# Two layers of attention and feed-forward on one core: token rows reach their expert slots by indirect DMA instead of by a one-hot matmul, and the shared network stands ahead of the experts

**Trace summary.** How to read it: one execution, slowest core, us unless ns; L and a number is a source line. 1 busy time by engine, 2 the same in 40 slices (tenths; PEclk the granted TensorE clock), 3 DMA queues, 4 the chain that set the end, 5 groups by cost and what they waited for, 6 DMA issues and landing times.

```text
span 583.3 us, 9841 instructions
## 1 busy us (share of the span) xinstructions
PE 481.6 (83%) x3261; PEld 319.4 (55%) x3268; DVE 362.9 (62%) x1107; ACT 270.2 (46%) x678; POOL 149.4 (26%) x225
## 2 busy tenths in 40 slices
PE   3797899987379999998635799999999978877885
PEld 2454566654237446754315567767767745654553
DVE  4799999998649602317209665365365386489772
ACT  2487788874326213221001556356356355244552
POOL 0000000011330009317750243243243243213121
PEclk9999999998879999998866999999999997998997
DMA  8990000000500508943480000000000000000000
GB/s 207 316 182 6 0 3 2 2 1 2 138 12 2 174 1 237 281 130 98 101 81 3 0 1 2 1 1 1 1 2 1 1 1 1 1 1 19 9 19 27
DMA packets 28369, 30.14 MB, mean 52 GB/s; under 512 B 4673, under 2 KB 26402, under 8 KB 28066
## 3 DMA queue, kind: packets, MB, share of 16 engines
q1 hardware_dynamic: 25554, 24.74, 15.5%
q0 software_dynamic: 1536, 4.20, 4.3%
q10 hardware_dynamic: 1232, 0.60, 0.4%
HBM read 26.38 MB, written 3.15 MB: 51 GB/s over the span
## 4 chain that ended last, share of the span: by engine, by line
PE 58%; DVE 19%; issue 11%; ACT 6%; POOL 3%; DMA 2%; ACTq 0%; DVEq 0%; POOLq 0%
PE bank L845 5%; PE bank L818 5%; PE bank L763 5%; PE bank L867 4%; PE bank L833 4%; PE bank L857 4%; PE bank L777 3%; DVE work L1416 3%; PE bank L588 3%; PE bank L935 3%; PE bank L599 2%; DVE work L1423 2%; PE bank L795 2%; ACT work L1202 2%; PE bank L608 2%
## 5 line engine op out<-in xcount | busy, mean ns | idle before, releaser
L1202 ACT ACTIVATE work<-bank,nmx 128x256 f32<-128x256 f32 x128 | 58.9, 472 | 57.2 <-DVE nmx L1661 57.1
L1905 POOL TENSOR_SCALAR work<-work,R 128x256 f32<-128x256 f32 x128 | 58.9, 478 | 94.1 <-DVE R L1673 94.1
L1416 DVE CUSTOM_DVE_ANT_0 work<-bank,Nw 128x256 f32<-128x256 f32 x128 | 46.5, 419 | 7.3 <-PE bank L574 7.2
L1661 DVE TENSOR_REDUCE nmx<-bank 128x2 f32<-128x512 f32 x64 | 41.2, 685 | 11.5 <-PE bank L845 11.3
L845 PE MATMUL bank<-work 64*128 64x256 f32 x256 | 44.2, 421 | 3.5 <-ACT work L1202 3.1
L857 PE MATMUL bank<-arena,kvb 128*64 128x256 f32 x256 | 36.2, 402 | 6.6 <-DVE arena L1652 6.6
L1058 ACT ACTIVATE bank<-bank 128x512 f32<-128x512 f32 x64 | 34.9, 595 | 10.3 <-PE bank L574 10.3
L1896 POOL DMA_INDIRECT arena<-eout,idx x32 | 31.4, 983 | 30.8 <-DMA eout<-work 21.5
L833 PE MATMUL bank<-ident,work 128*128 128x128 f32 x256 | 36.4, 289 | 2.4 <-POOL work L1905 2.4
L1423 DVE TENSOR_SCALAR work<-work,M 128x256 f32<-128x256 f32 x128 | 36.3, 346 | 0.0
L1065 ACT ACTIVATE work<-bank 128x512 f32<-128x512 f32 x64 | 34.8, 601 | 2.7 <-PE bank L588 2.7
(11 more groups left out here) (220 smaller groups left out, 967.5 us busy)
## 6 DMA issues: line engine op xcount, KB each, us to landing
work<-in_wg SPq DMA_DIRECT2D x16, 176.0 KB, 4.0
work<-in_wu SPq DMA_DIRECT2D x16, 176.0 KB, 4.4
work<-in_wd SPq DMA_DIRECT2D x16, 176.0 KB
arena<-in_wq SPq DMA_DIRECT2D x1, 2048.0 KB, 10.5
arena<-in_woT SPq DMA_DIRECT2D x1, 2048.0 KB, 17.4
eout<-work SPq DMA_DIRECT2D x16, 128.0 KB, 3.7
arena<-in_kcqT SPq DMA_DIRECT2D x1, 1536.0 KB, 20.6
arena<-in_w13T SPq DMA_DIRECT2D x1, 1408.0 KB, 8.1
```

The lines of the kernel that those rows point to most:

```text
L1202: act.activation(E2[:, j % 2, t, h, :], bank[h][:, t * S:(t + 1) * S], ACT.Exp, bias=nmx[:, j % 2, h, t:t + 1], accum_out=S2[:, j % 2, h, ...
L1416: dve.tensor_tensor_reduce(L[:, i % 4, t, :], bank[XB[i % 4]][:, t * S:(t + 1) * S], maskN[:, g, t, :], 1.0, -3.4e38, ALU.add, ALU.max, M[ ...
L1661: dve.tensor_reduce(nmx[:, j % 2, h, :], bank[h][:, :].rearrange("p (t s) -> p t s", t=TB), AX_X, ALU.max, negate=True).then_inc(mx_ready, 1)
L1905: pool.tensor_scalar(E2[:, j % 2, t, h, :], E2[:, j % 2, t, h, :], R2[:, j % 2, h, t:t + 1], 1.0, ALU.mult, ALU.mult).then_inc(en2_ready, 1)
```

**Old kernel.**

| What | Value |
|---|---|
| Measured time | 585.01 us (584.79 to 585.24) |
| The profiled execution: its own time, its span | 585.08 us, 583.3 us |
| Busy over the span | TensorE 481.6 us, VectorE 362.9, ScalarE 270.2, GpSimd 149.4 |
| Granted TensorE clock, mean; from 281 to 312 us | 0.94; 0.67 |
| The write of the gather indices (`idx`) | begins at 197.7 us, takes 180 ns |
| The load of `in_wq`, 2048 KB, from issue to landing | 10.5 us |
| A gather (arena<-eout), from issue to landing | 1.7 to 5.2 us, median 3.7 |
| One exponential pass of the latent attention (L1202) | 472 ns, four a head pair, and 202 ns for the read of each sum |
| A row maximum (L1661), two a head pair | 685 ns |

**Computes.**

```python
scores = jax.nn.softmax(x @ gate_w.T, axis=-1)
topk_w, topk_i = jax.lax.top_k(scores, K)                  # E, K, I = 16, 4, 176; IS = 352; CAP = 128
topk_w = topk_w / (topk_w.sum(-1, keepdims=True) + 1e-20)
...
buf = jnp.full((E, CAP + 1), T, dtype=jnp.int32).at[se, slot].set(tok)[:, :CAP]
wbuf = jnp.zeros((E, CAP + 1), x.dtype).at[se, slot].set(flat_w[order])[:, :CAP]
xg = xpad[buf]                                             # 128 slots for each expert, width 256
gact = jax.nn.silu(jnp.einsum('ech,ehi->eci', xg, w_gate))
mid = gact * jnp.einsum('ech,ehi->eci', xg, w_up)
eout = jnp.einsum('eci,eih->ech', mid, w_down) * wbuf[..., None]
y = jnp.zeros((T + 1, h), x.dtype).at[buf.reshape(-1)].add(eout.reshape(-1, h))[:T]
shared = jax.nn.silu(x @ sw_gate) * (x @ sw_up) @ sw_down
return (y + shared).reshape(b, s, h)
```

**Change tried.** The one-hot tiles and their matmuls go. VectorE computes a row number for each token and choice; GpSimd scatters the normalised rows with 32 indirect DMAs into a DRAM tensor, `xrows`, which was filled with zeros early; two DMAs of 8 experts each bring it back, and TensorE transposes the slots, two experts at a time. The shared network, all of it, comes between the folding of the weights and the experts. Of the 32 gathers, 16 (two batches) remain ahead of the latent attention, and 16 go into its loop, one for each head pair, with one addition on VectorE for each. The split of w2 moves into the expert loop. The latent attention has buffers of its own for the transposed weights (`ET2`, `cxT`), apart from the gather buffer.

```diff
+            sp.wait_ge(zero_ready, 2)
+            sp.dma_start(xrows[0:ZROW, :].rearrange("(e p) d -> p e d", p=P),
+                         xln[:, 0, :].unsqueeze(1).to_broadcast([P, E, D])).then_inc(st_z, 16)
...
-            sp.wait_ge(disp_mm, 8)
-            sp.dma_start(swg[:, :, :], a["swg"].rearrange("(k p) n -> p k n", p=P)).then_inc(ld_sh, 16)
-            sp.dma_start(swu[:, :, :], a["swu"].rearrange("(k p) n -> p k n", p=P)).then_inc(ld_sh, 16)
+            sp.wait_ge(st_rows, 16 * NT * TOPK)
+            for i in range(2):
+                sp.dma_start(slots[:, 8 * i:8 * i + 8, :],
+                             xrows[8 * i * CAP:(8 * i + 8) * CAP, :].rearrange("(e p) d -> p e d", p=P),
+                             ).then_inc(ld_slots[i], 16)
...
-            for g in range(4):
-                pe.wait_ge(disp_ready, (g + 1) * NT)
+            pe.wait_ge(ld_sh, 32)
+
+            def shared_in(c, i):
+                n = 3 * c + i
+                m = min(P, IS - i * P)
+                pe.wait_ge(shm_ready, max(n - 1, 0))
+                for wt, bk in ((swg, 0), (swu, 2)):
+                    for k in range(KT):
+                        mm = pe.matmul(bank[bk + n % 2][0:m, :], wt[:, k, i * P:i * P + m],
+                                       xlnT[:, k, c * 512:(c + 1) * 512], start=k == 0, stop=k == 1)
+                mm.then_inc(shg_mm, 1)
+
+            def shared_out(c):
+                pe.wait_ge(shm_ready, 3 * c + 3)
+                for t in range(4):
+                    pe.wait_ge(shd_add, max(c * 4 + t - 1, 0))
+                    for i in range(3):
+                        m = min(P, IS - i * P)
+                        mm = pe.matmul(bank[4 + t % 2][:, 0:D], smid[0:m, i, t * P:(t + 1) * P], swd[0:m, i, :],
+                                       start=i == 0, stop=i == 2)
+                    mm.then_inc(shd_mm, 1)
+
+            for i in range(3):
+                shared_in(0, i)
+            shared_out(0)
+            for i in range(3):
+                shared_in(1, i)
+            shared_out(1)
+
+            def slot_transposes(p):
+                pe.wait_ge(ld_slots[p // 4], 16)
+                if p >= 2:
+                    pe.wait_ge(slot_evac, p - 1)
                 for k in range(KT):
-                    pe.wait_ge(disp_evac, max(n - 1, 0))
-                    for t in range(NT):
-                        for i, part in enumerate((xhi, xlo)):
-                            mm = pe.matmul(bank[n % 2][:, :], part[:, t, k * P:(k + 1) * P],
-                                           disp[:, t, 4 * g:4 * g + 4, :].rearrange("p e s -> p (e s)"),
-                                           start=t == 0 and i == 0, stop=t == NT - 1 and i == 1)
-                    mm.then_inc(disp_mm, 1)
-                    n += 1
-            pe.wait_ge(disp_evac, 8)
+                    for i in range(2):
+                        c = (2 * k + i) * P
+                        mm = pe.transpose(bank[6 + p % 2][:, c:c + P], slots[:, 2 * p + i, k * P:(k + 1) * P], ident[:, :])
+                mm.then_inc(slot_mm, 1)
+
+            slot_transposes(0)
+            slot_transposes(1)
+            pe.wait_ge(shd_add, NT)
             for e in range(E + 2):
                 if e < E:
                     pe.wait_ge(ld_gu[e % NW], 32 * (e // NW + 1))
+                    pe.wait_ge(slot_evac, e // 2 + 1)
                     if e >= 2:
                         pe.wait_ge(exm_ready, e - 1 + 1)
                     for k in range(KT):
                         mm = pe.matmul(bank[e % 2][:, 0:2 * IE], xgT[:, k, e * CAP:(e + 1) * CAP],
                                        wgu[:, e % NW, k, :], start=k == 0, stop=k == 1)
                     mm.then_inc(exg_mm, 1)
+                    if e % 2 == 1 and e // 2 + 2 < E // 2:
+                        slot_transposes(e // 2 + 2)
                 if 1 <= e <= E:
                     g = (e - 1) % 2
...
-            link(dve.scalar_tensor_tensor(slotf[:, :, :], rank, NO_SLOT, keep[:, :, :], ALU.subtract, ALU.mult), base)
-            link(dve.tensor_scalar(slotv[:, :, :], slotf[:, :, :], NO_SLOT, None, ALU.add), base)
-            for g in range(4):
-                for t in range(NT):
-                    dve.tensor_tensor(disp[:, t, 4 * g:4 * g + 4, :],
-                                      iotah[:, :].unsqueeze(1).to_broadcast([P, 4, CAP]),
-                                      slotv[:, t, 4 * g:4 * g + 4].unsqueeze(2).to_broadcast([P, 4, CAP]),
-                                      ALU.is_equal).then_inc(disp_ready, 1)
-
             link(dve.tensor_tensor(key[:, :, :], rowof[:, :].unsqueeze(1).to_broadcast([P, NT, E]), rank,
                                    ALU.subtract), base)
             link(dve.tensor_tensor(key[:, :, :], key[:, :, :], keep[:, :, :], ALU.mult), base)
             for t in range(NT):
                 link(dve.max(keytop[:, t, :], key[:, t, :]), base)
+            link(dve.scalar_tensor_tensor(aside[:, :, :], keytop[:, :, 0:TOPK], 0.0, rowno[:, :, :], ALU.is_equal,
+                                          ALU.mult), base)
+            link(dve.scalar_tensor_tensor(aside[:, :, :], keytop[:, :, 0:TOPK], -1.0, aside[:, :, :], ALU.mult,
+                                          ALU.add), base)
+            dve.tensor_scalar(to_row[:, :, :], aside[:, :, :], float(ZROW), None, ALU.add).then_inc(idx_ready, 1)
             dve.tensor_scalar(idx[:, :, :], keytop[:, :, 0:TOPK], -1.0, float(ZROW), ALU.mult,
...
+                if e in (4, 6, 8, 10, 12, 14):
+                    dve.wait_ge(ld_w13, 16 * 4)
+                    split_w2((e - 4) // 2)
+            dve.engine_nop().then_inc(wsplit_ready, 1)
 
             def combine(t):
 
                 dve.wait_ge(g_ld[t], 16 * TOPK)
...
+            def merge(g, i):
+
+                t, k = g * TB + i // TOPK, i % TOPK
+                dve.wait_ge(g_ld[i], (16 * TOPK if i < 4 else 0) + 16 * (g - 1))
+                link(dve.scalar_tensor_tensor(X[:, t, :], gath[:, t * TOPK + k, :], wk[:, t, k:k + 1],
+                                              X[:, t, :], ALU.mult, ALU.add), base)
+
+            combine(0)
+            combine(1)
+            layernorm_stats(0, base, l2_veps)
+            att_ln_apply(0)
+            dve.wait_ge(shd_add, NT)
...
             att_keys(0)
             att_max(0, 0, first=True)
             att_inverse(0, 0, first=True)
+            combine(2)
             att_max(0, 1, first=True)
             att_inverse(0, 1, first=True)
-            base += steps[0]
-            ATT_STEPS = 4
+            combine(3)
             for b in range(B - 1):
-                base2 = b * ATT_STEPS + base
-                steps[0] = 0
                 for j in range(2, AH // 2):
                     att_back_evac(b, j - 2)
                     att_max(b, j)
                     att_context_evac(b, j - 2)
                     if j == 2:
-                        layernorm_stats(b + 1, base2, l2_veps)
+                        if b > 0:
+                            merge(b + 1, 7)
+                        layernorm_stats(b + 1, base, l2_veps)
                     if j == 3:
                         dve.wait_ge(l2_T_mm, b + 1)
                         att_ln_apply(b + 1)
                     att_inverse(b, j)
+                    if j > 2 and b + 2 < B:
+                        merge(b + 2, j - 3)
                 for j in range(2):
                     att_back_evac(b, j + 6)
                     att_max(b + 1, j)
                     att_context_evac(b, j + 6)
                     att_inverse(b + 1, j)
+                    if b + 2 < B:
+                        merge(b + 2, j + 5)
...
+            pool.wait_ge(idx_ready, 1)
+            pool.wait_ge(st_z, 32)
+            for t in range(NT):
+                for k in range(TOPK):
+                    pool.indirect_dma_start(out=xrows[:, :],
+                                            out_offset=bass.IndirectOffsetOnAxis(ap=to_row[:, t, k:k + 1], axis=0),
+                                            in_=xall[:, t, :], in_offset=None).then_inc(st_rows, 16)
...
+            def fetch(t, k, signal):
+                pool.indirect_dma_start(out=gath[:, t * TOPK + k, :], out_offset=None, in_=eout[:, :],
+                                        in_offset=bass.IndirectOffsetOnAxis(ap=idx[:, t, k:k + 1], axis=0),
+                                        ).then_inc(signal, 16)
+
+            def fetch_later(g, i):
+
+                if i < 4 or g > 2:
+                    pool.wait_ge(g_ld[i], (16 * TOPK if i < 4 else 0) + 16 * (g - 2))
+                fetch(g * TB + i // TOPK, i % TOPK, g_ld[i])
+
+            pool.wait_ge(idx_ready, 2)
             pool.wait_ge(st_eout[0], 16 * (E // 2) + 16)
             pool.wait_ge(st_eout[1], 16 * (E // 2) + 16)
-            pool.wait_ge(st_z, 16)
-            for t in range(NT):
-                if t == 6:
+            for t in range(4):
+                for k in range(TOPK):
```

(175 more changed lines are left out.)

9 lines of the change are left out of this document (removed).

**Outcome.** The edit cost 3.7% of the run time.

The changed kernel took 606.43 us (median of 10 runs, 603.3 to 610.1) against 584.9 us (10 runs, 580.7 to 586.68): 1.037 times as long, 95% interval 1.034 to 1.041. The forecast was 572 us. The profiled execution took 604.89 us, with a span of 603.1.

The account below looks back on a forecast made before the run. Two limits were seen before the attention: TensorE's one-hot matmuls, then GpSimd's gathers. First row maximum 23 us earlier, plus 3 and 8 given back in attention, minus 1: -13 us, giving 572 us, range 560 to 583.

Parts of the forecast that it names:

- TensorE has the shared network meanwhile, and is free at 227: Before the experts: the shared network's 96 matmuls run on TensorE during the scatters and reload, ending at 227 us.
- the scatters' own end: Before the experts: 32 scatters, if priced like gathers, end near 220 us and land near 223.
- 31 + 4: Shared network on TensorE: 31 us for 48 matmuls of 512 columns and 48 of 256, plus 4 us of fill.
- the 23 us that were forecast there: Ahead of the latent attention: its first row maximum comes near 304 us, 23 us earlier than 327.8.
- The price of a scatter: On GpSimd: a scatter costs what a gather does, about 1.27 us apiece.
- experts with the slot transposes inside: Experts begin near 230 us and carry 4 us of transposes, so the first gather starts near 273.
- from the first gather to the first row maximum: Ahead of attention: twelve gathers and the root 16 us, then norm, transposes and eight queries at a low clock 14.
- The one-hot matmuls' 27.8 us: Between folded weights and attention: the one-hot matmuls on TensorE, 27.8 us from 191.7, are the first limit.
- 3 + 8 - 1: Attention: 3 us for additions delaying the first two head pairs, 8 us for 16 in-loop additions, minus 1 for the fp16 split.
- 0.5 had been set down: Attention, VectorE: each of 16 head pairs carries an addition that may wait for its gather, 0.5 us each, 8 us.
- The strongest way to the slower side: Scatters at 1.6 us each (experts 10 us later) and 1.3 us VectorE stalls a pair (13 us more): 595 us; slower 0.11.

**Why the prediction was wrong.**

**The main cause.** 32 indirect DMAs issued back to back on GpSimd (one each 1.27 us) lie over a chain in which TensorE and ScalarE hand PSUM banks to each other. PSUM is the memory into which TensorE writes its results; a copy out of it waits for the semaphore that TensorE raises. TensorE's semaphore updates, mostly 0.01 to 0.02 us after the matmul's end elsewhere, came up to 11.4 us late there and, for the last groups, 24 to 25 us. Eight copies that had filled 186.2 to 191.6 us ended at 227.3. The shared network, the experts and the attention all started 33 to 36 us later than forecast. Without the scatters (the experts then compute on zeros) the kernel took 569.7 us, 0.976 of the time before the change (0.969 to 0.983); with the same bytes sent by plain stores 570.2 and 570.3 us; with them, 606.4 us.

**The step that failed** was "TensorE has the shared network meanwhile, and is free at 227". It took for granted that GpSimd's scatters cost the other engines nothing, so that only the scatters' own end (near 223 us) and TensorE's own work could set the experts' start. The work was sized rightly: 48 and 48 matmuls with their fill took 37.0 us from 227.3 to 264.3, against 31 + 4. What was missing was a delay of 35 us ahead of it, which had been put at nothing. TensorE became free at 264.3 instead of 227, and the experts began at 265.5 instead of 230. The scatters' own end would not have moved them: where the scatters alone set the start (2.32 us apart, the last at 252.6) the first expert followed 9.0 us behind it, which from 221.5 gives 230.5, an estimate, as forecast.

**The warning stood in the trace of the kernel before.** There the shared network ran under the gathers, and ScalarE's silu had waited 32.0 us in two waits that the profile calls "remote", because no instruction ended when the semaphore rose; matmuls that ended at 285.85 us raised their semaphore at 305.45. I read the whole stretch from 260 to 328 us as the price of the gathers, 32 times 1.27 us, and blamed the GpSimd queue. Part of it was this same lateness: two waits of 8.7 and 15.6 us, in which the late silus lie, stand in the chain of waits there without a name. How much of the stretch would have gone without the lateness no run shows, nor how much of the 23 us that were forecast there would have come from it. The row that names no releaser was the one to follow up.

**What was right.** The price of a scatter (1.27 us with its gap, as a gather); the end of the scatters (220 forecast, 221.5); experts with the slot transposes inside (from the first expert to the first gather 42.4 us, against 43); from the first gather to the first row maximum 29.5 us against 31. The one-hot matmuls' 27.8 us did leave. And the attention lost what was forecast: from the first row maximum to the end of the span 265.7 us, 255.5 before, 10 us more, where 3 + 8 - 1 had been set down. The sum came right more than its terms did: VectorE waited 12.5 us there in 11 waits for gathers that had just been issued, and the 16 additions took 9.0 us, together 1.3 us a head pair where 0.5 had been set down. About half of that did not reach the time, as VectorE's waits for other engines in the attention fell from 71 to 53 us. By batches, the two with gathers in the loop lost 5.4 and 4.5 us (7 and 4 forecast), the third 3.6, and the fourth gained 2.5; what moved the last two was not looked for.

**The strongest way to the slower side was not the one that came.** It had scatters at 1.6 us each, and 1.3 us of VectorE for each head pair of the attention. The scatters took 1.27 us; the 1.3 us came, and yet the attention lost 10 us and not the 23 that go with them; the time was lost on engines that have no DMA to issue.

**What holds the signals up, as far as it is shown.** It is not the engine that waits: with the eight copies given to VectorE, VectorE's waits were as long (up to 11.9 us) and the kernel took 605.8 us. It is not the DMA traffic and not GpSimd as the issuer: 4 MB in 32 plain stores from GpSimd in 17.4 us and as many packets left every copy prompt. It takes the indirect form, in either direction, since the kernel before shows it with gathers. And it behaves as a backlog: with 2.32 us between scatters instead of 1.27 all of TensorE's updates were on time in the 48 us of scatters in which it worked, and in the back-to-back case the lateness begins about 6 us after the first scatter where TensorE issues many short matmuls, and 15 us after it where it issues fewer and longer ones, grows from there (0.3, 1.0, 3.0, 7.0, 7.1 and 11.4 us, then 24 to 25, in the changed kernel), and is gone within about 5 us of the last. Moved behind the folding, the scatters held up the silus of the shared network instead (the fourth by 15.5 us, the fifth by 22.0), and the kernel took 588.5 us. The gathers of the changed kernel delayed nothing: in the first twelve, back to back from 307.9 us, TensorE had almost nothing to run, and its next updates, from 326.5 us on, came on time; the sixteen in the attention are 3 us and more apart, and no update there was over 0.06 us late.

**What stays open** is which path backs up. The trace has a matmul's start and a modelled end; it does not tell whether results reached PSUM on time and only the signal was late, or both. On this the Trainium skill, page Perfetto Trace Analysis, section Tensor Engine Instruction, says that the profiler only estimates a matmul's end from its size, and that the semaphore is pushed once PSUM has acknowledged that all bytes are written; the trace agrees in so far as the end and the update came apart here, by up to 25 us. Another page of the Trainium skill, NOTIFIC — the notification-queue block, section Interfaces, says that the block which delivers the engines' trace records pushes back on its producers when one of its internal queues fills, and that this can stall an engine. The lateness might come by such a path, but no run here shows it: all of them were recorded by the profiler, and none was made to tell that path from another.

**What to carry to other kernels.**

A run of indirect DMAs on GpSimd can cost the other engines time even when GpSimd has nothing else to do: back to back they delayed the signals of TensorE by up to 25 us here, and with them ScalarE and VectorE, whichever waited. Put such a run under work with few handovers from TensorE (moved from the folding of the weights to the shared network, the same scatters cost 18 us less), space it out (2.3 us apart they delayed no signal here, but ended 31 us later, and nothing was gained), or use plain DMAs where the rows allow it. When a wait is put down to "remote" or "issue" although its producer ended long ago, look at when the semaphore was updated and what other queue was busy, before the stretch is booked as somebody's work.

**What the runs showed of the hardware that was not expected.**

- TensorE's semaphore updates mostly lag the modelled end of the matmul by 0.01 to 0.02 us, but by up to 25 us under 32 back-to-back scatters and up to 19.6 us under 32 gathers (128 rows of 1 KB, one each 1.27 us). Spaced at 2.32 us there was no such lag. TensorE was not late in seeing ScalarE's or VectorE's signals: under the scatters its next group started 0.14 to 0.15 us after the copy that freed its bank.
- A plain store of the same 128 KB tile kept GpSimd 0.54 us, against 0.985 us and a gap of 0.30 for the scatter.
- The granted clock fell with the idle TensorE: 0.59 on the mean from 188 to 226 us in the changed kernel, so mostly at the lower of its two levels, 1.2 GHz, after TensorE had stood waiting; 1.00 (2.4 GHz) from 190 to 228 us in the run without scatters. The cold start cost the shared network 2.4 us: 37.0 us, against 34.6 in the run without scatters.
